# The remainder of the second expert weights on VectorE instead of GpSimd

## The diff under test

The subtraction w2_raw - w2_hi is taken from GpSimd's queue, where it stood first for each expert, and put into VectorE's queue behind the split of the fourth group of layer 1 (m == 3). Its operands, its shape (128x2048) and the semaphores it waits for and raises stay the same.

```diff
+            def leave_w2(e):
+
+                dve.wait_ge(w2_split, e + 1)
+                flat = lambda t: t[:].rearrange("p a b -> p (a b)")
+                dve.tensor_tensor(flat(w2_lo), flat(w2_raw), flat(w2_hi).bitcast(F32), ALU.subtract).then_inc(w2_lost, 1)
+
...
                     split_h(e, m)
                     if e and m == AFTER[e]:
                         add_to_y(e - 1, B - 1)
+                    if m == 3:
+                        leave_w2(e)
...
             pool.memset(y[:], 0.0).then_inc(cleared, 1)
             for e in range(E):
-                pool.wait_ge(w2_split, e + 1)
-                pool.tensor_tensor(w2_lo[:].rearrange("p a b -> p (a b)"), w2_raw[:].rearrange("p a b -> p (a b)"),
-                                   w2_hi[:].rearrange("p a b -> p (a b)").bitcast(F32), ALU.subtract).then_inc(w2_lost, 1)
                 if e == 0:
```

## The computation

```python
slots = jnp.einsum('bnd,bnes->besd', xn, dispatch)
h = jnp.einsum('besd,edh->besh', slots, w1) + b1[None, :, None, :]   # 256 -> 1024
h = jax.nn.gelu(h, approximate=False)
eo = jnp.einsum('besh,ehd->besd', h, w2) + b2[None, :, None, :]      # 1024 -> 256
eo = eo.reshape(b, e * s, DIM)
out = jnp.einsum('bmd,bnm->bnd', eo, combine)
```

## The kernel as it stood

| what | value |
|---|---|
| median of 3 runs | 465.23 us (464.82 to 480.36) |
| the profiled execution | 461.13 us |
| its span on the slowest core (core 1) | 459.3 us |
| spans of the other cores | 455.0 to 458.4 us |
| PE busy (matmul) | 399.7 us, 87% |
| DVE busy | 307.8 us, 67% |
| ACT busy | 203.3 us, 44% |
| POOL busy | 152.8 us, 33% |
| DVE ex_h_hi L1637, 64 casts | 58.7 us, mean 917 ns |
| POOL ex_w_lo L1785, 8 times | 37.1 us, mean 4634 ns |

### Its profile

The page is one execution under the profiler, slowest core; times in us unless marked ns, Lnnn a source line. Parts: engine busy times, 40 slices in busy tenths (PEclk is TensorE's granted clock), DMA queues, the critical chain, the costliest instruction groups (busy, mean ns, idle before and its releaser), DMA issues.

```text
span 459.3 us, 7408 instructions; the slowest of 8 cores (455.0 to 459.3 us)
## 1 busy us (share of the span) xinstructions
PE 399.7 (87%) x2796; PEld 336.4 (73%) x2796; DVE 307.8 (67%) x573; ACT 203.3 (44%) x357; POOL 152.8 (33%) x151
## 2 busy tenths in 40 slices
PE   1878898968999999669799898998998989989985
PEld 0667787845767676447697896996987969969874
DVE  6656656566576773656867768658668588686664
ACT  3534535642344446415533624454435245445430
POOL 6740404072020000211354244514633545246430
PEclk9998989997899999959899899898998999989998
DMA  8822051121010000211220231132202211320001
GB/s 198 199 69 69 15 146 28 38 101 39 1 36 19 19 2 9 86 28 75 93 91 13 91 105 32 61 105 91 81 24 93 97 20 80 104 91 2 0 2 36
DMA packets 17415, 28.56 MB, mean 62 GB/s; under 512 B 10860, under 2 KB 13596, under 8 KB 15204
## 3 DMA queue, kind: packets, MB, share of 16 engines
q1 hardware_dynamic: 17380, 28.09, 20.6%
HBM read 24.40 MB, written 0.41 MB: 54 GB/s over the span
## 4 chain that ended last, share of the span: by engine, by line
PE 34%; DVE 13%; ACT 6%; issue 2%; ACTq 0%
PE ex_p_e L1554 20%; DVE ex_h_hi L1637 9%; PE ex_p_h L1539 6%; DVE ex_h_lo L1639 4%; ACT ex_h L1732 3%; ACT ex_w_hi L1736 2%; PE ex_p_c L1570 2%; PE ex_p_x L1520 2%; PE ex_p_l L1520 2%; PE ex_p_l L1502 2%; PE ex_p_l L1510 1%; DVE ex_y L1656 0%; DVE ex_slots_lo L1629 0%; ACT ex_slots_hi L1725 0%; PE ex_p_c L1564 0%
## 5 line engine op out<-in xcount | busy, mean ns | idle before, releaser
L1732 ACT ACTIVATE ex_h<-ex_p_h,b 128x512 f32<-128x512 f32 x64 | 43.4, 690 | 84.9 <-DVE ex_h_lo L1639 44.8
L1554 PE MATMUL ex_p_e<-ex_w_hi,ex_h_hi 128*128 128x256 f32 x256 | 74.9, 293 | 0.9 <-DVE ex_h_lo L1639 0.9
L1554 PE MATMUL ex_p_e<-ex_w_hi,ex_h_lo 128*128 128x256 f32 x256 | 73.9, 289 | 0.0
L1554 PE MATMUL ex_p_e<-ex_w_lo,ex_h_hi 128*128 128x256 f32 x256 | 73.7, 288 | 0.0
L1637 DVE CAST ex_h_hi<-ex_h 128x512 fp32r<-128x512 f32 x64 | 58.7, 917 | 16.5 <-ACT ex_h L1732 16.4
L1539 PE MATMUL ex_p_h<-ex_slots_hi,w_hi 128*128 128x512 f32 x128 | 53.0, 414 | 17.0 <-ACT ex_h L1732 17.0
L1785 POOL TENSOR_TENSOR ex_w_lo<-w_raw,ex_w_hi 128x2048 fp32r<-128x2048 f32 x8 | 37.1, 4634 | 47.9 <-ACT ex_w_hi L1736 47.9
L1539 PE MATMUL ex_p_h<-ex_slots_lo,w_hi 128*128 128x512 f32 x128 | 52.6, 411 | 0.0
L1539 PE MATMUL ex_p_h<-ex_slots_hi,w_lo 128*128 128x512 f32 x128 | 52.4, 409 | 0.0
L1554 PEld LDWEIGHTS ex_p_e<-ex_w_hi,ex_h_hi 128*128 128x128 f32 x256 | 50.9, 199 | 1.9 <-DVE ex_h_lo L1639 1.3
L1554 PEld LDWEIGHTS ex_p_e<-ex_w_hi,ex_h_lo 128*128 128x128 f32 x256 | 50.7, 198 | 0.6
(11 more groups left out here) (275 smaller groups left out, 880.0 us busy)
## 6 DMA issues: line engine op xcount, KB each, us to landing
w_raw<-in_ffn_w_dram SPq DMA_DIRECT2D x16, 1024.0 KB, 5.8
shared<-in_ctx_t_dram SPq DMA_DIRECT2D x4, 362.0 KB, 4.0
b<-in_ffn_b_dram SPq DMA_DIRECT2D x8, 128.0 KB, 3.0
w_raw<-in_ffn_slots_dram SPq DMA_DIRECT2D x1, 1024.0 KB, 7.1
qm_hi<-s_q_hi SPq DMA_DIRECT2D x16, 50.0 KB, 2.0
qm_lo<-s_q_lo SPq DMA_DIRECT2D x16, 50.0 KB, 2.0
qm_hi<-c_q_hi SPq DMA_DIRECT2D x16, 50.0 KB, 2.0
qm_lo<-c_q_lo SPq DMA_DIRECT2D x16, 50.0 KB, 2.0
```

The source lines that it names most:

```text
L1554: mm = pe.matmul(p_e[b % 2][:, 0:D], a[:, m, rows], w[:, m, :], start=m == 0 and n == 0, stop=m == HC - 1 and n == 2)
L1732: act.activation(h[:, m % 2, :], p_h[m % 3][:, 0:R], ACT.Gelu, bias=b1[:, e, m:m + 1]).then_inc(h_ready, 1)
```

## Measured

Run time went down by 4.8%.

The kernel after takes 442.75 us (440.81 to 443.55, 4 runs) against 465.02 us before in the same comparison: a ratio of 0.9522, 95% interval 0.9478 to 0.9565, so 4.8% less. The profiled execution took 442.23 us, with spans of 436.5 to 440.4 us on the eight cores.

What follows compares the result with a forecast made beforehand. TensorE was taken to bound the experts' part, held up by a loop through ScalarE's gelu and VectorE's splits. Saving about 2.5 us in each of 8 experts, 20 of 465.2 us, gave 445.5 us, range 440 to 454.

Steps and rivals of the forecast that it cites:

- The main cause: Experts' layer 1: GpSimd's w2 remainder (4.63 us) blocks VectorE's third cast, so TensorE waits for a gelu, 17.0 us in 8 waits.
- The step that VectorE is blocked for 3.95 us and its own subtraction takes 2.28 us: VectorE, each expert: third cast takes 4.37 us against median 0.42, blocked about 3.95 us; the moved subtraction takes 2.28 us.
- The step that the last column group of the first layer follows without a wait, layer 2 starts 3.3 us earlier, and TensorE then waits some 1.0 us for the late splits: TensorE, each expert: last group follows at 314.3 without waiting, layer 2 starts 3.3 us earlier, first batch waits some 1.0 us.
- The step that the clock costs 1.5 us more per expert: TensorE after the gelu wait: granted clock 0.89 instead of 0.99 over 15 us costs about 1.5 us more per expert.
- The sum, 8 x 2.5 = 20 us: Experts' part: some 3.5 us lost per expert, less 1.0 us of new waits, saves about 2.5 us, 20 of 465.2 us.
- The way in which it would have stayed within 2%: Layer 2: late waits lower the clock as before, only 8 x 1.0 = 8 us won, 457 us; chance within 2% 0.08.

## Looking back

### Why the prediction was right, and which of its terms was not

The forecast was 445.5 us with a range of 440 to 454; measured were 442.75 us, against 465.02 before. For each expert TensorE makes h in eight column groups (layer 1) and then the expert's output (layer 2); VectorE splits each group by a cast and a subtraction. In what follows, the "third cast" is that of the third group, the one that runs beside GpSimd's subtraction in the kernel before; "cast to addition" is the time from its start to VectorE's first addition for the expert's output; the "period" is the time from it to the third cast of the next expert. Single times are those of the slowest core of each profiled execution.

**The main cause.** GpSimd's subtraction of 128x2048 blocked VectorE's cast of the third group for as long as it ran. With VectorE late, ScalarE had no free buffer for its gelu and TensorE no free PSUM bank for the last group: it waited about 2.1 us, and in most experts its clock then fell to the lower level. In the kernel before that cast takes up to 4.39 us where the median is 0.42; in the kernel after none takes over 0.43, the wait is gone, and the period is 28.55 us instead of 31.1. With GpSimd's subtraction put back beside VectorE's own, its product used by nobody, the cast took 4.40 us again, TensorE waited 17.0 us in all again, and the kernel took 479.84 us, 37 us above the kernel after. Cut into four pieces on GpSimd it held up four VectorE instructions by 3.7 us together, one piece each. So these instructions of the two engines exclude one another for a whole instruction. The Trainium skill has this in "SBUF — State Buffer", section "Who interferes with whom": VectorE and GpSimd share a pair of ports under an exclusive lock; a cast in a two-port mode, or a VectorE operation with two inputs in SBUF beside a GpSimd instruction that reads SBUF, waits until the GpSimd instruction that came first is over. The traces here agree, for the cast (4.37 us, ending 0.28 us after GpSimd's 4.63 us) and for the subtraction (1.67 us instead of 0.69 beside a piece of GpSimd's).

**The step that VectorE is blocked for 3.95 us and its own subtraction takes 2.28 us.** Right in both numbers: the mean cast fell by 494 ns, times 64 and over 8 experts 3.95 us, and the new subtraction took 2.28 us in all eight experts. That was not the whole cost on VectorE: a product of the dispatch weights, once for each of seven experts, now starts each time beside a running subtraction of GpSimd and takes 1220 ns in the mean instead of 823. The prediction had no such term; it is 2.7 us of VectorE's time in all.

**The step that the last column group of the first layer follows without a wait, layer 2 starts 3.3 us earlier, and TensorE then waits some 1.0 us for the late splits.** Right: counted from the third cast, layer 2 started 8.43 us later before (319.01 - 310.58) and 5.09 us later after (308.14 - 303.05), 3.34 us less. The waits that the profile names in the first batch entry of layer 2 are 0.27 and 0.45 us in that expert, 0.7 us together; by the starts of the 24 matmuls of that entry (308.14 to 312.12 us, 0.12 apart where nothing holds them) it loses 1.2 us. The 1.0 us of the prediction lies between the two.

**The step that the clock costs 1.5 us more per expert.** This term was oversized. The lower clock follows the wait in six of the eight experts of the slowest core, and in two (waits of 2.08 and 1.73 us) it does not. Where it does, it costs the expert 0.84 us: from cast to addition 11.96 us in one expert of the kernel before and 11.12 in the next, at nearly the same wait. The rest of what TensorE loses is hidden, because it would have waited for VectorE's last splits: the expert at the full clock shows such a wait of 0.41 us.

**The sum, 8 x 2.5 = 20 us.** It came out, partly by luck. The seven periods, from the third cast of the first expert to that of the last, are 216.3 us before and 198.3 us after, 2.58 us for each. But the prediction had these 2.5 us as 1.5 for the clock and 1.0 for the rest, and the traces have them as 0.84 for the clock and 1.74 for the rest (11.12 - 9.38 us, at the full clock on both sides). Two errors of some 0.7 us cancelled. In the experts' part the traces show 18.1 us over seven periods and 1.8 us behind the last of those casts (26.5 against 24.7 us to the end), 19.9 us. The medians of the two kernels differ by 22.3 us, with an interval of 20.2 to 24.3. The 2.4 us above the traces' 19.9 lie in the spread of the runs or before the experts: the profiled execution of the kernel before took 461.13 us, 3.9 under the median of its kernel, and the first split of h comes between 208.6 and 215.2 us on the eight cores of the kernel before, and between 209.9 and 213.6 after. This remainder was not examined.

**The way in which it would have stayed within 2%,** late waits in layer 2 that lower the clock, did not come about: the granted clock is 1.00 from 235 us on. It is a real danger, though. With GpSimd's work in four pieces the waits in layer 2 were twice as long (11.4 us against 5.6), the clock fell in every other expert and cost 1.5 us there, and the kernel took 463.54 us, a ratio of 0.9994 to the kernel before; the rest of its distance to the kernel after goes with the blockage, which was still there. Had the clock fallen at that price in every expert of the kernel after, the period would have been some 30.05 us against 31.1, about 8 us for eight experts, as the prediction had it. This is an estimate; no run shows it.

**What the place in the queue adds.** The engine alone would not have done it. With VectorE's subtraction behind the split of the eighth group instead of the fourth the kernel took 488.38 us: no cast was blocked, but layer 2 waited 4.2 us for the remainder and ran its first batch at the lower clock. With the subtraction left out on both engines for seven of the eight experts the kernel took 440.85 us and a period 27.3 us, so at the chosen place 2.28 us of VectorE's time cost 1.2 us per expert. (From the first split of h to the end it was 5.7 us faster than the kernel after on the slowest cores; ahead of that split, where the two do the same, its slowest core was 5.0 us later.)

### What to carry to other kernels

Where a mean hides two kinds of durations (0.42 and 4.4 us for one shape), look at what the other of VectorE and GpSimd runs at that moment. Here a long operation on GpSimd cost VectorE's next cast nearly its whole length, and cutting it into four pieces only spread the same loss over four instructions (3.7 us instead of 3.95). Compare the blockage (3.95 us) with VectorE's own time for the work (2.28 us), and put the work where the slowest engine still has some in store. Price a fall of the clock by what ends the stretch, not by TensorE's own loss: it cost 0.84 us where VectorE was late anyway, and 1.5 and 2.2 us in two kernels where TensorE waited for nothing else.

### What was not expected of the hardware

The blockage goes both ways. In the kernel after, GpSimd's cast of 258 columns takes 0.40 us alone and 2.46 us beside VectorE's 128x2048 subtraction that began 0.19 us ahead of it (VectorE's and GpSimd's timelines):

```profile
315.62 2.39 DVE L1649 TENSOR_TENSOR w_lo<-w_raw,w_hi 128x2048 fp32r<-128x2048 f32 x1
...
315.81 2.46 POOL L1786 CAST ex_eo_hi<-ex_eo 128x258 fp32r<-128x258 f32 x1
...
319.06 0.40 POOL L1786 CAST ex_eo_hi<-ex_eo 128x258 fp32r<-128x258 f32 x1
```

Whether TensorE's clock falls after a wait is not settled by the length of the wait: after 2.10 us in one expert of the kernel before it fell to the lower level (matmuls of 0.63 us instead of 0.40), and after 2.08 us in the next it stayed at 2.4 GHz. With the subtraction left out for seven experts, the one wait of 2.8 us was followed by no fall on the slowest core. In the kernel with GpSimd's subtraction in four pieces, three waits of 0.43 to 0.45 us stand before a fall in one expert, and before none in the expert ahead of it. After a wait of 4.2 us, in the kernel with VectorE's subtraction behind the eighth group, a full batch of layer 2 ran at 1.2 GHz (granted clock 0.59 over 7 us, of which the batch is the first 5.5).
